# State sums as accumulating f32 transposes, a token-major tail, a one-Silu gate, and ternary weights turned inside the loop

**Trace summary.** One profiled execution on the slowest core, in us unless ns is written; L12 is line 12 of the kernel. 1 busy time (PEld: TensorE's weight loads), 2 busy tenths in 40 slices (PEclk: granted clock), 3 DMA queues, 4 the chain that ended last, 5 costly groups with the idle time before them and its releaser, 6 DMA issues. The chain is left out here.

```text
span 135.1 us, 1546 instructions; the slowest of 8 cores (129.1 to 135.1 us)
## 1 busy us (share of the span) xinstructions
PE 107.5 (80%) x414; PEld 74.9 (55%) x414; DVE 116.2 (86%) x286; ACT 84.9 (63%) x196; POOL 79.6 (59%) x43
## 2 busy tenths in 40 slices
PE   6919979995797437999966389998669899499970
PEld 6413543694376324877844277686448578268520
DVE  2040899999999999989899995989999999999992
ACT  3021699965997418999988982494898697400120
POOL 0000002994686959999359959825999966642320
PEclk9986999999959995599999955999999999959999
DMA  4899500089999600000000000000000000000004
GB/s 146 167 245 243 202 0 0 10 170 148 380 384 187 216 0 0 0 0 5 0 0 2 0 0 0 0 0 0 0 2 0 5 2 0 0 0 0 0 0 155
DMA packets 3946, 9.02 MB, mean 67 GB/s; under 512 B 305, under 2 KB 1233, under 8 KB 3938
## 3 DMA queue, kind: packets, MB, share of 16 engines
q1 hardware_dynamic: 3938, 8.93, 24.1%
HBM read 8.37 MB, written 0.56 MB: 66 GB/s over the span
## 5 line engine op out<-in xcount | busy, mean ns | idle before, releaser
L592 PE MATMUL early_drive<-diag_b,duT 128*128 128x256 f32 x128 | 37.6, 421 | 14.9 <-DVE early_decay L769 13.8
L323 POOL TENSOR_TENSOR drive<-du,b_rows 128x1024 f32<-128x1024 f32 x16 | 38.0, 2380 | 9.9 <-DVE du L752 6.4
L592 PEld LDWEIGHTS early_drive<-diag_b,duT 128*128 128x128 f32 x128 | 25.2, 208 | 23.9 <-DVE early_decay L769 10.3
L336 POOL TENSOR_TENSOR weighted<-weighted,c_rows 128x1024 f32<-128x1024 f32 x12 | 29.6, 2467 | 12.6 <-DVE weighted L790 12.3
L439 ACT ACTIVATE decay<-own_delta,a_neg 128x256 f32<-128x256 f32 x64 | 29.5, 464 | 6.8 <-DVE weighted L803 4.4
L425 ACT ACTIVATE early_decay<-reach,a_neg 128x256 f32<-128x256 f32 x64 | 31.5, 496 | 0.0
L612 PE MATMUL y_sum<-weighted,small 128*128 128x256 f32 x112 | 31.4, 409 | 0.0
L790 DVE TENSOR_TENSOR_SCAN weighted<-decay,drive 128x512 f32<-128x512 f32 x24 | 29.1, 1214 | 0.0
L769 DVE SCALAR_TENSOR_TENSOR early_decay<-early_decay,early_drive 128x256 f32<-128x256 f32 x64 | 25.6, 410 | 3.4 <-PE early_drive L592 2.7
L612 PEld LDWEIGHTS y_sum<-weighted,small 128*128 128x128 f32 x112 | 23.1, 209 | 6.2 <-issue 2.8
L349 POOL TENSOR_SCALAR neg_mean_w<-ones,row_sum 128x128 f32<-128x128 f32 x4 | 2.7, 690 | 22.2 <-DVE abs_w L887 22.2
(11 more groups left out here) (114 smaller groups left out, 151.1 us busy)
## 6 DMA issues: line engine op xcount, KB each, us to landing
b_rows<-bc_scratch SPq DMA_DIRECT2D x4, 512.0 KB, 10.6
c_rows<-bc_scratch SPq DMA_DIRECT2D x4, 512.0 KB, 10.8
w_ff<-in_w_ffn SPq DMA_DIRECT2D x1, 1024.0 KB, 10.2
gate<-in_rows SPq DMA_DIRECT2D x1, 1024.0 KB, 12.8
w_and_ctx<-in_w_and_ctx SPq DMA_DIRECT2D x2, 320.0 KB, 3.3
x1T<-in_xT SPq DMA_DIRECT2D x1, 512.0 KB, 14.2
out<-x1b SPq DMA_DIRECT2D x2, 256.0 KB, 2.1
w_and_ctx<-in_w_and_ctx SPq DMA_DIRECT2D x1, 384.0 KB, 7.6
```

The costliest lines, as they stand in the source:

```text
L323: pool.tensor_tensor(drive[:, group % DRIVE_RING], du[:, et % 2, BEFORE:].unsqueeze(1).broadcast_to([P, GN, OWN]), b_rows[:, g * GN:(g + 1 ...
L336: pool.tensor_tensor(slot, slot, c_rows[:, g * GN:(g + 1) * GN, :], ALU.mult).then_inc(s_pool_weighted, 1)
L592: last = pe.matmul(early_drive[:, pair % 2, c * PN * P:(c + 1) * PN * P], duT[:, et % 2, c, :], diag_b[:, g, c, j:j + PN, :].rearrange("p ...
```

**Starting point.**

| what | value |
|---|---|
| time, median of 2 runs | 136.66 us (136.46 to 136.85) |
| profiled execution, its own time | 137.16 us |
| its span on the slowest core (5) | 135.1 us (cores: 129.1 to 135.1) |
| busy: PE, DVE, ACT, POOL | 107.5, 116.2, 84.9, 79.6 us |
| DVE idle, from 33.70 us to 124.10 us | 3.8 us of 90.4 us |
| mean granted clock, 0 to 33.70, 45.80 to 62.00, 84.00 to 106.00 | 0.95, 0.79, 0.99 |
| one f32 weighted state into y_sum (two PE instructions, 256 columns) | last 6 states in 2.75 us |
| bn_stats of 128x128 on DVE (L951) | 0.28 us |
| Exp of 128x256 on ACT (L439), table load (L495) | 0.46 us, 1.28 us |
| e_plus of 128x257 on DVE, and of 128x255 while POOL writes diag_b (L729) | 0.42 us, 2.04 us |

**Task.**

```python
def _ssm_forward(hidden_states, z, ...):               # hidden_states = ctx, z = layernorm(x)
    x = einsum('ed,bld->bel', in_proj_w, hidden_states)
    u = silu(causal_conv(x) + conv_b)
    dt_lo, Bm, Cm = split(einsum('ke,bel->bkl', x_proj_w, u))
    delta = softplus(einsum('er,brl->bel', dt_proj_w, dt_lo) + dt_proj_b)
    A = -exp(A_log)
    state = state * exp(d_t[..., None] * A) + (d_t * u_t)[..., None] * B_t[:, None, :]   # scan over tokens
    y_t = einsum('ben,bn->be', state, C_t)             # 16 states summed
    y = (y + D * u) * silu(z)
    return swapaxes(y, 1, 2)

x = x + _ssm(ctx_1024, layernorm(x))
q = ternary_quantize(weight)        # +1 above 0.7*mean|w| of the row, -1 below minus that, else 0
x = x + einsum('bsi,oi->bso', layernorm(x), q) + bias
```

**Patch.**

- The 64 weighted states are no longer the moving side of an f32 matmul with an identity as weights (256 columns). They are the other operand of two 128-column transposes that accumulate, so that `y_sum` holds tokens on the partitions. All 32 pairs go this way, and `add_late` is gone.
- The gate is one Silu of `z * rstd - mean * rstd` on ScalarE, with a table load before and one behind, inside step 8; TensorE turns it and ScalarE copies it. `make_gate` on VectorE and the three-stage sigmoid are gone.
- y, the residual and the bn_stats are token-major and done tile by tile in the loop by VectorE; x1 is then turned for the feed, and ScalarE copies it. GpSimd no longer adds residuals, and the input is loaded untransposed.
- The ternary weights are compared on VectorE (`below`, then `centered`), centered by ScalarE, and turned by one transpose a block at pairs 3 to 6 instead of two matmuls a block, most of them ahead of the loop.
- All four gate bn_stats and `diag_d` stand between the first `make_du` and the loop on VectorE.
- The feeds stand at pairs 33, 34 and 36 for both token tiles, and the last one behind the loop.

```diff
-LATE_GROUPS = 2
-RESIDUAL_AT = (9, 13)
-SIGMOID_AT = (19, 21, 26)
-GATE_AT = (28, 45, 47, 61)
-PE_FIRST = {"ternary": {2: (2, (2, 3)), 5: (3, (0, 1, 2, 3))}}
-PE_SLOT = {"project_dt": 2, "turn_du": 7}
-FEED_AT = (29, 33)
+ACT_FIRST = {"own_delta": 1, "seed": 2, "center": (3, 4, 5, 6), "ternary": (9, 11, 13, 15)}
+GATE_AT = 8
+PE_FIRST = {"ternary": (3, 4, 5, 6)}
+PE_SLOT = {"project_dt": 3, "turn_du": 7}
+TURN_GATE_AT = (8, 9)
+COPY_GATE_AT = (18, 20)
+TURN_X1_AT = (16, 25, 33)
+COPY_X1_AT = (34, 52)
+FEED_AT = (33, 34, 36)
...
# GpSimd
-            for e in range(ET):
-                pool.wait_ge(s_ternary, e + 1)
-                pool.tensor_scalar(neg_mean_w[:, e, :], ones[:, 0:P], row_sum[:, e:e + 1], -1.0 / DI, ALU.mult, ...
+            for et in range(ET):
+                pool.wait_ge(s_x1, et + 1)
+                cols = slice(et * P, (et + 1) * P)
+                pool.tensor_tensor(x1b[:, :, cols], x1[:, :, cols], ff_bias[:, cols].unsqueeze(1).broadcast_to([P, TT, P]),
+                                   ALU.add).then_inc(s_biased, 1)
...
# ScalarE
+            def center(e):
+                act.wait_ge(s_neg_mean, 1)
+                act.activation(centered[:, e, :], centered[:, e, :], ACT.Identity,
+                               bias=neg_mean_w[:, e:e + 1]).then_inc(s_centered, 1)
+            def make_gates():
+                act.wait_ge(s_newton[0], NEWTON + 3)
+                act.preload_act_table_set("silu_and_others")
+                for e in range(ET):
+                    act.activation(gate[:, e, BEFORE:], gate[:, e, BEFORE:], ACT.Silu, bias=shift[:, e:e + 1],
+                                   scale=rstd[0][:, e:e + 1]).then_inc(s_gate, 1)
+                act.preload_act_table_set("natural_log_exp_and_others")
+            def copy_gate(half):
+                act.wait_ge(s_gate_turned, half + 1)
+                act.activation(gateT[:, 2 * half:2 * half + 2].rearrange("p e t c -> p (e t c)"), proj[:],
+                               ACT.Copy).then_inc(s_gate_copied, 1)
+            def copy_x1(et):
+                act.wait_ge(s_x1_turned, et + 1)
+                act.activation(x1T[:, et, :], proj[:, 0:OWN], ACT.Copy).then_inc(s_x1T, 1)
...
-            for k in range(2):
-                copy_ternary(k)
             copy_duT(0)
...
# TensorE
             def add_skip(et):
                 if et > 0:
-                    pe.wait_ge(s_y, et)
-                pe.matmul(y_sum[:, 0:OWN], diag_d[:, et, :], u[:, et, BEFORE:], start=True, stop=False)
+                    pe.wait_ge(s_x1, et)
+                for t in range(TT):
+                    pe.matmul(y_sum[:, t * P:(t + 1) * P], u[:, et, BEFORE + t * P:BEFORE + (t + 1) * P], diag_d[:, et, :],
+                              start=(t == 0), stop=False, skip_group_check=True)
...
                 for i in range(PN):
-                    last = pe.matmul(y_sum[:, 0:OWN], ident, weighted[:, group % WEIGHTED_RING, pair % PG * PN + i, :],
-                                     start=False, stop=((p == NP - 1 or pair == PE_PAIRS - 1) and i == PN - 1))
+                    for t in range(TT):
+                        last = pe.matmul(y_sum[:, t * P:(t + 1) * P],
+                                         weighted[:, group % WEIGHTED_RING, pair % PG * PN + i, t * P:(t + 1) * P], ident,
+                                         start=False, stop=(p == NP - 1 and i == PN - 1), is_transpose=True,
+                                         skip_group_check=True)
...
+            def turn_x1(et):
+                pe.wait_ge(s_duT, min(et + 3, ET))
+                pe.wait_ge(s_x1, et + 1)
+                if et > 0:
+                    pe.wait_ge(s_x1T, et)
+                for t in range(TT):
+                    last = pe.transpose(proj[:, t * P:(t + 1) * P], x1[:, t, et * P:(et + 1) * P], ident)
+                last.then_inc(s_x1_turned, 1)
+            def turn_ternary(k):
+                if k == 0:
+                    pe.wait_ge(s_centered, ET)
+                else:
+                    pe.wait_ge(s_ternary_copied, k)
+                for e in range(ET):
+                    last = pe.transpose(y_sum[:, e * P:(e + 1) * P], centered[:, e, k * P:(k + 1) * P], ident)
+                last.then_inc(s_ternary_turned, 1)
+            def feed(e):
+                pe.wait_ge(s_x1T, e + 1)
+                if e == 0:
+                    pe.wait_ge(s_start, STEPS)
+                for t in range(TT):
+                    last = pe.matmul(fed_banks[t], x1T[:, e, t * P:(t + 1) * P], ternary[:, e, :], start=(e == 0),
+                                     stop=(e == ET - 1))
...
-            turn_ternary(0, range(ET))
-            turn_ternary(1, range(ET))
-            turn_ternary(2, (0, 1))
             turn_du(0)
-            for pair in range(PE_PAIRS + SUM_LAG):
+            for pair in range(PAIRS + SUM_LAG):
...
+                if pair in TURN_X1_AT:
+                    turn_x1(TURN_X1_AT.index(pair))
+                if pair in FEED_AT:
+                    feed(FEED_AT.index(pair))
...
+            turn_x1(ET - 1)
+            feed(ET - 1)
...
# VectorE
             def take_y(et):
...
+                dve.wait_ge(s_summed, NP * (et + 1))
+                dve.wait_ge(s_gate_copied, et // 2 + 1)
+                dve.wait_ge(ld_x, 16)
+                cols = slice(et * P, (et + 1) * P)
+                dve.tensor_tensor(y_own, y_own, gateT[:, et], ALU.mult).then_inc(s_gated, 1)
+                dve.wait_ge(s_gated, et + 1)
+                dve.tensor_tensor(x1[:, :, cols], y_own, x1[:, :, cols], ALU.add).then_inc(s_x1, 1)
+            def x1_moments(et):
+                dve.wait_ge(s_x1, et + 1)
+                for t in range(TT):
+                    dve.bn_stats(x1_stats[:, t, et, :], x1[:, t, et * P:(et + 1) * P]).then_inc(s_stats[1], 1)
...
-            for e in range(ET):
-                dve.tensor_scalar(diag_d[:, e, :], ident, d_skip[:, e:e + 1], None, ALU.mult).then_inc(s_diag_d, 1)
...
+                dve.tensor_scalar(below[:, e, :], w_ff[:, e, :], neg_threshold[:, e:e + 1], None, ALU.is_lt).then_inc(s_below, 1)
+            for e in range(ET):
+                dve.wait_ge(s_below, e + 1)
+                dve.scalar_tensor_tensor(centered[:, e, :], w_ff[:, e, :], threshold[:, e:e + 1], below[:, e, :], ALU.is_gt,
+                                         ALU.subtract, accum_out=row_sum[:, e:e + 1]).then_inc(s_ternary, 1)
+            dve.wait_ge(s_ternary, ET)
+            dve.tensor_scalar(neg_mean_w[:], row_sum[:], -1.0 / DI, None, ALU.mult).then_inc(s_neg_mean, 1)
-            gate_moments(range(ET - 1))
...
             for piece in range(len(pieces(0))):
                 round_off(0, piece)
                 log_max(0, piece)
                 make_delta(0, piece)
                 make_du(0, piece)
...
-            gate_moments([ET - 1])
+            gate_moments(range(ET))
+            for e in range(ET):
+                dve.tensor_scalar(diag_d[:, e, :], ident, d_skip[:, e:e + 1], None, ALU.mult).then_inc(s_diag_d, 1)
...
                 if et == 0 and n == DVE_FIRST["gate"]:
-                    row_rstd(0, ET)
...
+                    gate_rstd()                       # the same Newton step, its intermediate values in PSUM
-                for e, at in enumerate(GATE_AT):
-                    if k == at:
-                        make_gate(e)
                 if et > 0 and et <= ET - 1 and n == DVE_SLOT["take_y"]:
                     take_y(et - 1)
-                    if et == ET - 1:
-                        add_residual(et - 1)
+                    x1_moments(et - 1)
```

More of the change, by code:

```diff
@@ L86, in by_pool, with build @@
     return sum(g not in DVE_GROUPS for g in range(group))
-def build(nc, w_and_ctx_h, small_h, w_dt_h, w_ffn, rows, xT, b_ff, out):
+def build(nc, w_and_ctx_h, small_h, w_dt_h, w_ffn, rows, x_own, b_ff, out):
     with ExitStack() as ctx:
@@ L244, in build @@
         s_summed = sem("s_summed")
-        s_sigma = sem("s_sigma")
         s_gate = sem("s_gate")
-        s_late = sem("s_late")
-        s_y = sem("s_y")
+        s_gate_turned = sem("s_gate_turned")
+        s_gate_copied = sem("s_gate_copied")
+        s_gated = sem("s_gated")
+        s_x1 = sem("s_x1")
+        s_x1_turned = sem("s_x1_turned")
         s_x1T = sem("s_x1T")
-        s_x1T_late = sem("s_x1T_late")
         s_fed = sem("s_fed")
-        s_x1_turned = sem("s_x1_turned")
-        s_x1_early = sem("s_x1_early")
         s_biased = sem("s_biased")
-        s_x1 = sem("s_x1")
         s_stats = [sem(f"s_stats{i}") for i in range(2)]
@@ L453, in absolute @@
                     act.wait_ge(ld_ff, 16)
-                act.activation(abs_w[:, e, :], w_ff[:, e, :], ACT.Abs,
+                act.activation(below[:, e, :], w_ff[:, e, :], ACT.Abs,
                                accum_out=abs_sum[:, e:e + 1]).then_inc(s_abs_w, 1)
-            def sign(e):
-                act.activation(sign_w[:, e, :], w_ff[:, e, :], ACT.Sign).then_inc(s_sign_w, 1)
```

(107 more changed lines are left out.)

118 lines of the change are left out of this document (25 added, 93 removed).

**Predicted.** VectorE was taken to bound the kernel where the change acts. Terms: +2.7 ahead of the loop, -3.0 in it, -2.0 recovered from TensorE, +1.0 ScalarE, +0.5 tail, about 1 us less: 135.8 us, within 132.0 and 139.2 us.

**Effect.** The edit cost 5.8% of the run time.

| | before | after |
|---|---|---|
| time, median | 136.78 us (10 runs, 135.79 to 136.96) | 144.21 us (11 runs, 143.43 to 145.54) |
| ratio after to before, 95% interval | | 1.0585 (1.0531 to 1.0639) |
| spans of the cores in the profiled execution | 129.1 to 135.1 us | 137.9 to 143.4 us |
| busy PE, DVE, ACT, POOL, slowest core | 107.5, 116.2, 84.9, 79.6 us | 100.3, 112.9, 88.8, 75.5 us |

The change costs 7.4 us by the medians; the ratio says 5.9%. The chip has a slower state that some executions fall into: the medians here are over all runs, the ratios and their intervals over the fast ones alone, and the profiles of two experiments, TensorE kept busy and the gate without its table loads, are of slow executions. TensorE, VectorE and GpSimd are all busy for less time than before, and ScalarE for 3.9 us more, so on VectorE the loss is waiting and order, not work.

A forecast was written before the change was run, and what follows sets the result against it.

The forecast's parts named there:

- it has slack there, and I charge 1 us: First tile, ScalarE: tables, four Silus, four centerings and four copies, 9 us where 1.2 us stood, charged at 1 us.
- the right danger: First tile: ScalarE, making decays in the same queue, holds VectorE up 4 us, total about 140 us; slower had chance 0.20.
- The loop starts some 2.5 to 3 us later.: Ahead of the loop: VectorE's gate statistics and diag_d, about 4.0 us where 0.9 us stood; +2.7 us in the sum.
- Net 3 us less: VectorE in the loop: loses gate products, 4.7 us, and about 0.9 us of Newton step; gains three takes and bn_stats.
- 2 us recovered from TensorE: In the loop: cheaper state sums, 0.22 us where 0.46 was, recover 2 us of VectorE's 2.7 us of waits.
- The tail gives nothing back, +0.5 us.: Tail: VectorE's 4.1 us of late sums go, but TensorE becomes the limit from the third tile's x1; +0.5 us.

**Why the prediction was wrong.**

The forecast was 135.8 us, 1 us faster, between 132.0 and 139.2 us; measured were 144.21 us against 136.78 us, a ratio of 1.0585, slower and outside the range.

**The main cause.** ScalarE, whose in-order queue makes the decays, starves VectorE in the first tile. VectorE waited for ScalarE's early decays 6.4 us in the loop (mean of eight cores) where it had waited 0.9 us, 5.5 us of the 8.0 us by which the profiled executions differ at the end of the work (138.05 us against 130.04 us, means of eight cores). Two parts of the change make the most of it, and each was undone alone. The second tile's projection was moved from the third to the fourth pair on TensorE; ScalarE, which does nothing past it in its queue, waited for projections 8.4 us instead of 1.0 us. With the projection back in its pair the kernel took 140.86 us, a ratio of 1.031 to the kernel before where the whole change has 1.0585. And the gate's burst at step 8, two table loads of 1.28 us and four Silus in 2.07 us, stands close behind that wait. With the table loads left out and Exp for Silu the ratio was 1.041. The late start of the loop is in it too: with diag_d and three gate statistics back in their old place, and nothing else undone, ScalarE waited 0.6 us for the second tile's projection instead of 5.5 us, VectorE waited 4.6 us for early decays instead of 6.4 us, and the ratio was 1.040. With all three of these and a later third feed, it was 0.996 (0.991 to 1.001), and the stretch from the first scan to the second tile's du took 7.94 us, 7.75 us in the kernel before and 13.02 us in the changed one.

**The step that failed: "it has slack there, and I charge 1 us."** The forecast saw ScalarE's tables, Silus, centerings and copies fall into the first tile and charged 1 us for them. Their size was about right: 9 us foreseen, 9.8 us busy (4.7 us for loads and Silus, four centerings of 0.71 us, four copies of 0.58 us); the price took ScalarE's idle time (it was busy for 63% of the span) as room, and did not ask what its queue waits for next. Slack helps only if the queue may run ahead into it. Here, on the slowest core, the slack was one block of 6.2 us of waiting for TensorE ahead of the burst (4.5 to 6.5 us on six others of the eight cores, 1.25 us on one), which the work behind it could not use, and behind the burst stood decays that VectorE then waited 3.58 us for. The diff's one-number change of the projection's pair was not priced at all. The prediction named the right danger, ScalarE holding VectorE up by 4 us in the first tile with a time of about 140 us, and gave slower too small a chance.

**"The loop starts some 2.5 to 3 us later."** This priced four gate statistics and diag_d ahead of the loop. Right in kind, too small: 4.5 us later by the means (33.16 to 37.62 us), 3.4 us at the first scan. diag_d was priced at 4 x 0.28 us, measured while GpSimd was idle; beside GpSimd's drives the same four instructions took 2.82 to 4.93 us on six cores, and 0.84 us on the two where GpSimd stood idle. The kernel before had shown the like, an e_plus of 255 columns at 2.04 us beside GpSimd's work where 257 columns took 0.42 us. The four compares of `below`, 1.67 us on VectorE, were left out of the sum; the first tile's du still ended 0.2 us sooner than before. The Trainium skill, "GPSIMD Engine Reference", section 8, Key points, says that GpSimd shares its SBUF interfaces with VectorE, with contention for VectorE instructions in a two-port mode or with two SBUF inputs. The Trainium skill, "VectorE: DVE Perf Modes", section Mode 2×_2P, counts an f32 tensor_scalar in SBUF to that mode. By these two, diag_d and half_var are of the kind that is held, and a bn_stats isn't; the trace agrees, with half_var at 2.12 us for 4 columns beside a drive and at 0.20 us on two cores where GpSimd stood idle, and bn_stats of 512 columns at 0.68 us while GpSimd wrote its first drive.

**"Net 3 us less" in the loop, and 2 us recovered from TensorE.** The forecast took the gate products off VectorE and counted 2 us of its waits for TensorE as recovered by cheaper sums. From the second tile's du to the take of the third tile's y the mean fell from 66.16 to 64.37 us, 1.8 us. VectorE's lighter work is real. The 2 us of recovered waits were not there: VectorE's waits for TensorE's drives, 2.7 us, were the figure of one core, and the mean over eight was 1.1 us before and 1.4 us after, although a state's sum did become as cheap as foreseen (0.24 us, 0.22 forecast). A cheaper sum on an engine that is waited for so little buys little.

**"The tail gives nothing back, +0.5 us."** Right in mechanism and nearly in size. On the slowest core TensorE ran without a gap from x1 of the third tile to the last sum, and VectorE waited 5.2 us there (4.7 us by the mean of the cores); from the take of the third tile to the end it took 16.3 us where 15.1 us stood, +1.1 us. With the third feed moved behind the last sum that wait fell to 3.6 us (3.2 us by the mean), and the end came 1 us sooner, by the profiles; the times are too spread to show it.

**The clock.** TensorE's granted clock, on the slowest core, was 0.50 from 36 to 48 us (0.86 on the slowest core before), the 1.2 GHz level, after TensorE had waited for VectorE's du and products. It is a consequence first. With matmuls added that nothing reads, the clock was 1.00 from 24 to 36 us on the slowest core, and the kernel was no faster (147.5 us, ratio 1.065, interval 1.053 to 1.077). And with the projection, the order ahead of the loop, the table loads and the third feed undone together and no matmul added, the kernel was level with the one before at a clock of 0.59 from 24 to 36 us (mean of the cores; 0.98 before, 0.71 in the changed kernel), while from 36 to 48 us the clock was 0.76 where 0.55 stood (0.83 before). The low clock adds to the late projection, which like the drive ahead of it took 2.07 us at half clock, and 1.1 us each at full clock in the kernel before. How much of the loss a full clock through the first tile would take away by itself isn't shown, since the added matmuls did not hold it there and cost time of their own.

**What stays open.** Moving the gate from step 8 to step 17 made the kernel slower still (149.54 us, ratio 1.086), and no readable profile shows why.

**What to carry to other kernels.**

Busy share says nothing of where an engine can take more work. For an engine that feeds the bottleneck from an in-order queue, walk its queue from the new work to the next thing that the bottleneck needs, and ask what it waits for just ahead: a burst behind a wait is paid nearly in full, however idle the engine is on the mean (here about 2.4 us for two table loads of 2.56 us). Price every moved issue slot in a diff, single numbers too, by who waits for it, and read the price of an instruction where its neighbours will be, not where it stands now. Where cores of one program differ by more than the effect, average landmarks over all of them before a wait of one core goes into a sum.

**What the runs showed of the hardware.**

- Four VectorE tensor_scalar instructions of 128x128 f32 in SBUF took 0.84 us on two cores, where GpSimd stood idle meanwhile, and 2.82 to 4.93 us on the other six, beside GpSimd's tensor_tensor instructions of about 2.35 us. On one core, three drives ran back to back in 6.95 us from 31.21 us, and diag_d, begun at 33.70 us, took 4.93 us:

```profile
31.21 6.95 POOL L317 TENSOR_TENSOR drive<-du,b_rows 128x1024 f32<-128x1024 f32 x3 [1.70 <-DVE du L749]
33.70 4.93 DVE L892 TENSOR_SCALAR diag_d<-small 128x128 f32<-128x128 f32 x4
```

- Switching ScalarE's table to Silu and back, with four Silus of 256 columns between, took 4.7 us in all (52.57 to 57.26 us), 2 x 1.28 + 2.07 us, with 0.02 us between the parts. The Trainium skill, "ScalarE: Activation LUTs", section What ACT_TABLE_LOAD costs, gives 1283 ns for the load and 1380 ns more for a drain. The trace agrees on the load; of the drain it shows at most 0.02 us here, so the measurement decides.
- Accumulating f32 transposes of 128x128 follow each other at 0.12 us (16 in 1.91 us), against 0.23 us for each of the two instructions of an f32 matmul with 256 columns.
